# Causal attention's scores in row tiles of 32 rows, two groups at a time

### What is the reference?

```python
scores = jnp.einsum('bhcqd,bhckd->bhcqk', qc, kk) / np.sqrt(Wd_)
mask = (kidx <= W + j) & (kidx >= j + 1) & ((kidx >= W) | (cidx > 0))
scores = jnp.where(mask[None, None], scores, jnp.finfo(scores.dtype).min)
attn = jax.nn.softmax(scores, axis=-1)
out = jnp.einsum('bhcqk,bhckd->bhcqd', attn, vv)
```

### What does the change do?

The masked queries become one block of four copies for each sequence (`GH` = 4 instead of `H` = 16): copy i keeps head i of every group at once, since each group is read through its own 32 rows. The scores of a group use those 32 rows alone, and two groups are issued behind each other into the two banks. Both banks must be free before a pair is issued. The flag of the branch is read once in a half. The shifted branch is rearranged to fit.

```diff
+        headsel4 = place("headsel4", [P, GH])
-        qblk = place_half("qblk", [P, HB, H, T], starts)
+        qblk = place_half("qblk", [P, HB, GH, T], starts)
...
-        def causal_q_group(engine, a, b, g):
-
-            heads = slice(GH * g, GH * g + GH)
-            return engine.tensor_tensor(qblk[a][:, b, heads, :],
+        def causal_q_heads(engine, a, b):
+
+            return engine.tensor_tensor(qblk[a][:, b, :, :],
                                         qT2[a][:, bass.ts(b, T)].unsqueeze(1).broadcast_to([P, GH, T]),
-                                        headsel[:, heads].unsqueeze(2).broadcast_to([P, GH, T]), ALU.mult)
+                                        headsel4[:, :].unsqueeze(2).broadcast_to([P, GH, T]), ALU.mult)
...
-                for g in range(G):
-                    causal_q_group(pool, a, 1, g).then_inc(qblk_pool[a], 1)
-                    pool.wait_ge(qblk_pool[a], g + 1)
+                causal_q_heads(pool, a, 1).then_inc(qblk_pool[a], 1)
...
+            dve.wait_ge(consts_ready, 2)
+            link(dve.tensor_reduce(headsel4[:, :], headsel[:, :].rearrange("p (g i) -> p i g", g=G), AX.X, ALU.max))
...
-                for g in range(G):
-                    causal_q_group(dve, a, 0, g).then_inc(qblk_dve[a], 1)
+                causal_q_heads(dve, a, 0).then_inc(qblk_dve[a], 1)
...
-                def causal_scores(st):
-
-                    b, g, out = st // G, st % G, (BY, BZ)[st % 2]
-                    if st == 0:
+                def group_rows(st):
+                    return slice(GD * (st % G), GD * (st % G) + GD)
+
+                def causal_scores(first_step):
+
+                    b, steps_now = first_step // G, (first_step, first_step + 1)
+                    if first_step == 0:
                         pe.wait_ge(v2_ready[a], 1)
-                    if st >= 2:
-                        pe.wait_ge(e2_exp[a], st - 1)
-                    pe.wait_ge((qblk_dve, qblk_pool)[b][a], g + 1)
...
-                    if st == 0 or a == 0:
+                    else:
+                        pe.wait_ge(e2_exp[a], first_step)
+                    pe.wait_ge((qblk_dve, qblk_pool)[b][a], 1)
+                    if first_step == 0:
                         pe.nop(nofuse=True)
                         safe2[0] = pe.value_load(fast2[0:1, a:a + 1], min_val=0, max_val=1)
...
                     with pe.Else():
-                        mm(bank(out), keys, queries, start=True, stop=True).then_inc(s2_ready[a], 1)
+                        for st in steps_now:
+                            rows = group_rows(st)
+                            mm(bank((BY, BZ)[st % 2]), kT2[a][rows, bass.ts(b, T)],
+                               qblk[a][rows, b, :, :].rearrange("p i q -> p (i q)"), start=True,
+                               stop=True).then_inc(s2_ready[a], 1)
...
                 for st in range(ST):
-                    causal_scores(st)
+                    if st % 2 == 0:
+                        causal_scores(st)
                     if st >= 2:
                         causal_values(st - 2)
                     yield
```

More of the change, by code:

```diff
@@ L239, in build @@
         qkv_out, qk_saved, v2_ready = sem2("qkv_out"), sem2("qk_saved"), sem2("v2_ready")
+        shift2_added = sem2("shift2_added")
         qblk_dve, qblk_pool = sem2("qblk_dve"), sem2("qblk_pool")
@@ L1209, in tail @@
                 safe2 = [None]
-                def causal_scores(st):
-                    b, g, out = st // G, st % G, (BY, BZ)[st % 2]
-                    if st == 0:
-                        pe.wait_ge(v2_ready[a], 1)
-                    if st >= 2:
-                        pe.wait_ge(e2_exp[a], st - 1)
-                    pe.wait_ge((qblk_dve, qblk_pool)[b][a], g + 1)
-                    keys = kT2[a][:, bass.ts(b, T)]
-                    queries = qblk[a][:, b, GH * g:GH * g + GH, :].rearrange("p i q -> p (i q)")
-                    masks = bank(out).rearrange("p (i k) -> p i k", i=GH)
-                    if st == 0 or a == 0:
+                def group_rows(st):
[3 more added lines that the diff above has]
+                    if first_step == 0:
+                        pe.wait_ge(v2_ready[a], 1)
+                    else:
+                        pe.wait_ge(e2_exp[a], first_step)
+                    pe.wait_ge((qblk_dve, qblk_pool)[b][a], 1)
+                    if first_step == 0:
                         pe.nop(nofuse=True)
@@ L1225, in causal_scores @@
                     with pe.If(safe2[0] < 1):
[L1227 to L1244, removed]
-                    with pe.Else():
-                        mm(bank(out), keys, queries, start=True, stop=True).then_inc(s2_ready[a], 1)
+                        for st in steps_now:
+                            rows, g, out = group_rows(st), st % G, (BY, BZ)[st % 2]
+                            masks = bank(out).rearrange("p (i k) -> p i k", i=GH)
+                            mm(masks, ident_bf[:, :], mask_bf[:, :].unsqueeze(1).broadcast_to([P, GH, T]), start=True,
+                               stop=False, skip_group_check=True)
+                            for i in range(GH):
+                                last = mm(ps[:, out, bass.ts(i, T)], qblk[a][rows, b, i, :], kT2[a][rows, bass.ts(b, T)],
+                                          start=False, stop=True, skip_group_check=True)
+                            last.then_inc(max2_scores[a], 1)
+                            pe.wait_ge(rowmax2_ready[a], st + 1)
+                            for i in range(GH):
+                                last = mm(ps[0:1, out, bass.ts(i, T)], rmax2[:, st % 2, i:i + 1], ident[:, :],
+                                          start=True, stop=True, skip_group_check=True)
+                            last.then_inc(shift2_rows[a], 1)
+                            pe.wait_ge(shift2_ready[a], st + 1)
+                            mm(bank(out), ones2[0:1, :],
+                               e2[a][b][0:1, GH * g:GH * g + GH, :].rearrange("p i q -> p (i q)"), start=True,
+                               stop=False, skip_group_check=True).then_inc(shift2_added[a], 1)
+                            mm(masks, ident_bf[:, :], maskT_bf[:, :].unsqueeze(1).broadcast_to([P, GH, T]), start=False,
+                               stop=False, skip_group_check=True)
+                            pe.wait_ge(shift2_added[a], st + 1)
+                            mm(bank(out), kT2[a][rows, bass.ts(b, T)],
+                               qblk[a][rows, b, :, :].rearrange("p i q -> p (i q)"), start=False, stop=True,
+                               skip_group_check=True).then_inc(s2_ready[a], 1)
@@ L1248, in causal_values @@
+                    with pe.Else():
+                        for st in steps_now:
+                            rows = group_rows(st)
+                            mm(bank((BY, BZ)[st % 2]), kT2[a][rows, bass.ts(b, T)],
+                               qblk[a][rows, b, :, :].rearrange("p i q -> p (i q)"), start=True,
+                               stop=True).then_inc(s2_ready[a], 1)
                 def causal_values(st):
```

### What did one profiled run look like?

One profiled execution on the slowest core, in us unless ns is written; L12 is line 12 of the kernel. 1 busy time (PEld: TensorE's weight loads), 2 busy tenths in 40 slices (PEclk: granted clock), 3 DMA queues, 4 the chain that ended last, 5 costly groups with the idle time before them and its releaser, 6 DMA issues.

```text
span 308.3 us, 8321 instructions
## 1 busy us (share of the span) xinstructions
PE 273.9 (89%) x3554; PEld 201.8 (65%) x3555; DVE 128.3 (42%) x348; ACT 176.2 (57%) x248; POOL 47.8 (16%) x72
## 2 busy tenths in 40 slices
PE   6897999977999978977998889999698999989995
PEld 2465756754668656654766436777598637988994
DVE  5595174101542101574332931233576823664121
ACT  6166367885577884672797666786253343415340
POOL 5401004020000030010005362000010651000000
PEclk9598699997799997999899999999999999999999
DMA  8269992992059600002987600000000000000000
GB/s 212 58 106 207 236 273 39 205 204 77 0 87 202 128 2 2 2 2 43 199 173 295 256 4 2 2 2 2 3 0 3 0 4 0 3 0 19 0 2 17
DMA packets 4657, 23.70 MB, mean 77 GB/s; under 512 B 1315, under 2 KB 1924, under 8 KB 2500
## 3 DMA queue, kind: packets, MB, share of 16 engines
q1 hardware_dynamic: 4212, 22.83, 30.8%
q10 hardware_dynamic: 402, 0.23, 0.3%
HBM read 9.17 MB, written 0.26 MB: 31 GB/s over the span
## 4 chain that ended last, share of the span: by engine, by line
PE 69%; DVE 10%; issue 7%; ACT 7%; POOL 4%; DMA 2%; SPq 1%; DVEq 0%; ACTq 0%; POOLq 0%
PE ps L1083 16%; PE ps L1069 13%; PE ps L1335 9%; ACT probs L521 6%; PE ps L1010 5%; PE ps L1017 5%; PE ps L1246 4%; PE ps L1282 2%; PE ps L1313 2%; PE ps L1314 2%; PE ps L1315 2%; DMA ctxT<-in_ctx 2%; PE ps L1257 2%; POOL e_a L475 1%; PE ps L1289 1%
## 5 line engine op out<-in xcount | busy, mean ns | idle before, releaser
L521 ACT ACTIVATE probs<-ps 128x1024 f32<-128x1024 f32 x128 | 123.6, 1024 | 57.6 <-PE ps L1069 57.5
L1083 PE MATMUL ps<-probs,vx 128*9 128x128 f32 x2048 | 70.6, 280 | 2.0 <-issue 2.0
L1069 PE MATMUL ps<-qx,kx 64*128 64x256 f32 x512 | 55.5, 324 | 12.6 <-ACT probs L521 7.2
L1083 PEld LDWEIGHTS ps<-probs,vx 128*9 128x9 f32 x2048 | 51.2, 92 | 19.5 <-issue 12.1
L1069 PEld LDWEIGHTS ps<-qx,kx 64*128 64x128 f32 x512 | 37.9, 194 | 31.7 <-ACT probs L521 15.8
L576 ACT ACTIVATE hid<-ps 128x256 f32<-128x256 f32 x64 | 22.7, 383 | 20.6 <-PE ps L1315 20.6
L1335 PE MATMUL ps<-w,hid 128*128 128x128 f32 x256 | 32.2, 276 | 1.8 <-DVE y L966 1.7
L1335 PEld LDWEIGHTS ps<-w,hid 128*128 128x128 f32 x256 | 30.3, 192 | 2.5 <-issue 2.5
L1010 PE MATMUL ps<-ctxT,wkv 97*128 97x512 f32 x32 | 21.4, 768 | 3.9 <-DMA ctxT<-in_ctx 2.6
L451 POOL TENSOR_TENSOR rstd<-rstd,neg_half 128x2 f32<-128x2 f32 (+1 forms) x8 | 6.2, 777 | 103.3 <-DVE rstd L793 49.3
L1017 PE MATMUL ps<-wkv,ctxT 97*128 97x128 f32 x128 | 19.9, 306 | 2.0 <-DVE klo L649 2.0
(11 more groups left out here) (219 smaller groups left out, 298.7 us busy)
## 6 DMA issues: line engine op xcount, KB each, us to landing
kx<-khi SPq DMA_DIRECT2D x32, 256.0 KB, 5.2
kx<-klo SPq DMA_DIRECT2D x16, 256.0 KB, 5.3
w<-in_w SPq DMA_DIRECT2D x2, 2048.0 KB, 11.1
ctxT<-in_ctx SPq DMA_DIRECT2D x3, 768.0 KB, 8.4
kx<-kx SPq DMA_DIRECT2D x1, 1024.0 KB, 7.9
wa<-in_wa SPq DMA_DIRECT2D x1, 960.0 KB, 9.4
ctxT<-in_ctx SPq DMA_DIRECT2D x2, 384.0 KB, 5.0
xb<-in_x SPq DMA_DIRECT2D x1, 256.0 KB, 3.2
```

Of the source, the lines that this page charges most:

```text
L521: nc.scalar.activation(probs[:, m % NBUF_P, :].rearrange("p (a n) -> p a n", a=2), score_buf(m), ACT.Exp).then_inc(probs_ready, 1)
L1069: last = mm(ps[:, 2 * (m % 2) + half, bass.ts(n, PT)], kx[rows, par, g, k:k + P], qx[rows, par, g, 0:PT], start=True, stop=True)
L1083: last = mm(ps[32 * i:32 * i + VW, PO + par, bass.ts(g, T)], vx[:, par, 2 * t + n, GH * g + i, :], probs[:, m % NBUF_P, bass.ts(i // 2 * 4 ...
```

### How long did it take before?

| what | value |
|---|---|
| time, median of 3 runs | 307.78 us (306.68 to 308.52) |
| profiled execution: time, span | 310.3 us, 308.3 us |
| TensorE busy | 273.9 us (89%) |
| ScalarE busy | 176.2 us (57%) |
| VectorE busy | 128.3 us (42%) |
| GpSimd busy | 47.8 us (16%) |
| chain of waits: TensorE, VectorE, ScalarE, GpSimd | 69%, 10%, 7%, 4% |
| chain, causal scores (L1246) | 4% |
| chain, causal values (L1257) | 2% |

### What was expected?

The prediction took TensorE to bound the kernel in two stretches where the change acts, with GpSimd's causal select also on the first half's chain. Gains of 1.8 + 1.0 + 1.0 - 0.2 = 3.6 us gave 304.2 us, range 301.5 to 307.0.

### What happened to the run time?

Run time went up by 1.9%.

The kernel became slower. Four executions of the changed kernel took 310.73 to 314.38 us, median 312.96; the kernel before, beside them, had a median of 308.15 us. The ratio is 1.0188, 95% interval 1.0108 to 1.0268. (Ratios leave disturbed executions out, medians hold all, so a median can lie away from its ratio.) A later comparison on one chip gave 1.0232 (1.0116 to 1.0349).

A forecast was written before the change was run, and what follows sets the result against it.

The forecast's parts named there:

- Do row tiles overlap?: Causal scores: one group's second pass runs beside the next group's first, 1.6 us a pair in place of 2.1.
- The wait for both exponentials: Causal steps: a pair waits for both earlier exponentials, 0.61 us each; values (0.68 us) fill that, period about 2.3 us.
- a gain of 1.8 us in the second half: Second half's causal steps, bound by TensorE alone: each period 0.45 us less, four times.
- 1.0 us from TensorE: First half's causal steps: TensorE is the chain for the last two pairs, 1.0 us more gained.
- 1.0 us from the masked products: First half: VectorE makes one product instead of four, 1.9 of 2.50 us go; partly hidden, so 1.0 us counted.
- The way to a slower kernel: Two-pass fp32 tiles do not overlap, a pair keeps 2.1 us, waiting adds 0.2 us: 309.3 us; slower given 0.09.
- The 0.2 us that I put down for setup: The small setup reduction was said to cost 0.2 us at most.

### Why was the prediction wrong?

I predicted 304.2 us, a gain of 3.6; the kernel became 1.9% slower (1.0188, 1.0108 to 1.0268).

**The main cause: TensorE's granted clock.** The prediction priced every pass at its duration of before, at the full clock. With the change the clock fell to half (1.2 in place of 2.4 GHz) for about 10 of the 16 us of the second half's causal steps and for about 7 us of the first half's; the trace of the kernel before shows 1.00 in both. The four passes of a pair, 1.13 us at the full clock, then take 2.08 us. With dense 128-row matmuls put in TensorE's idle time, the clock of the second half held, those steps took 12.84 us in place of 15.98 us on the same chip, and the kernel 308.04 us in place of 312.57 us, level with the kernel before (ratio 1.0054, 0.9981 to 1.0126). Of these 4.5 us, 3.1 are the second half's steps; 2.5 us between the two traces go with a fall of the clock in untouched code, which only the trace without fillers has, and the first half took 1.0 us longer with fillers. This is the step that failed: a duration was carried over without asking whether the new work holds the clock.

**Why it falls** is shown in part: idle time and rows both bear on it, and their border is open. The pairs leave TensorE idle: filling that time held the second half's clock, with 128-row fillers and with 32-row ones. And the rows matter: with row tiles but one group at a time, which issues the scores' passes in the order of before, over 32 rows in place of 128, TensorE was busy for 19.00 of 19.00 us at half clock, and the kernel took 324.37 us. With the change's order and full rows, the clock fell behind an idle time of 2.01 us, but TensorE brought it back within 4 us and held it in spite of waits of 1.05, 0.39 and 0.59 us. With one of the two waits undone the clock still fell, with 1.04 us of idle time left. With row tiles one at a time and the one idle time filled, the trace of the longest of four executions (322.12 us) shows the fall after 5.80 busy us; the other three took 312.59 to 315.96 us, at or below the 316 us that I reckoned for a clock that holds. So whether 32-row scores without idle time let the clock fall is open. In the first half the scores are not the whole cause: in three of nine traces with row tiles its fall began 1.1 to 1.5 us ahead of them, and what else caused it no run shows. The Trainium skill ("TensorE: Matmul & The Clock Gate", Part 1) says the clock follows how busy TensorE has been. The trace with 19.00 busy us at half clock differs, if busy is read as the profile's busy time; the measurement decides.

**Do row tiles overlap?** I predicted three passes' time for the four passes of a pair of groups, 1.6 us. It was better: the two groups ran in step, 1.13 us for both.

**The wait for both exponentials** was mis-sized. The change lets a pair of groups start only when the exponentials of the pair before are both done. I let the matmuls by the values (0.68 us) fill that wait and reckoned 2.3 us from pair to pair, in place of 2.8, and a gain of 1.8 us in the second half (four times 0.45; 2.8 less 2.3 is 0.5, a small slip). Since both groups end together, both exponentials (1.08 us) follow the scores, TensorE idles 0.87 to 1.53 us, and it took 2.55 to 2.66 us from pair to pair at the full clock. With the clock held, the second half's steps took 12.84 us against 12.94 before: a gain of 0.1 us. So even at the full clock this half gave next to nothing: of the 1.8 us forecast, 1.7 are this term's error, beside the 3.1 us of the clock.

**The first half** I priced at 1.0 us from TensorE and 1.0 us from the masked products. These steps became 1.84 us shorter in the one pair of traces, in spite of its 7 us at half clock. That the sum came out near is luck in part, since it has no term for the clock, and the two parts are not separated. VectorE's masked product fell from 2.50 to 0.69 us as reckoned, and the split of the weights behind it began 1.2 us sooner, as the weights' load now bound it by 0.41 us.

**The way to a slower kernel** that I named, 309.3 us from tiles that do not overlap and a wait of 0.2 us a pair, was not what happened: the tiles overlapped. Its sum, some 1.5 us over the kernel before, leaves out the 1.0 us that I counted for the masked products. In the kernel with the change's order and full rows, where nothing overlaps, that wait measured 0.15 and 0.34 us a pair, and the kernel took 313.50 us; there the second half's first pair also waited for two masked products, and the clock fell.

**Open:** 1.5 us of the 3.1 us between the traces before and after lie in untouched work between the halves, where the clock fell for 3.4 us; it fell there too in the kernel with full rows and the change's order, and not in every kernel with row tiles. The medians lie 4.8 us apart, and no trace shows the rest. The 0.2 us that I put down for setup can't be seen: the stretch up to the first half's steps took 166.0 to 169.7 us in the traces.

### What carries over to other kernels?

Before making matmuls shorter or narrower in a stretch where little else runs on TensorE, read the granted clock beside the busy time: here, with scores in 32 rows, it stood at half for some 10 us of steps that left TensorE idle, and for 19.00 us in which TensorE was never idle. Price the new work at either clock, 1.13 or 2.08 us a pair here. Where two products that run side by side feed one engine in turn, look at when they end: ending together can cost the overlap that the next stage lived from.

### What did the runs show that I had not expected?

- With row tiles, one group at a time, TensorE was busy for 19.00 of 19.00 us at a granted clock of 0.50: the profile's busy time does not tell whether work holds the clock.
- With matmuls that compute nothing in TensorE's idle time the kernel took 308.04 us in place of 312.57; 3.1 us of the 4.5 are the second half's steps, where the clock held.
- Two fp32 products in different 32-row tiles, issued one behind the other, ran both passes in step: 1.13 us for four passes of 512 columns, where one over 128 rows takes 1.12 us for two.
